# A four-layer graph network: the second part's loop written out, and ELU computed from rows scaled once on VectorE

## What was changed

- `ticks` no longer has a loop: every tick is written out with constant graph numbers.
- L1's end: VectorE scales the attended rows once from PSUM into `rl` (one pass of 128x512, the row factor broadcast), which also frees the bank for the next transposes (`rows_scaled`); ScalarE takes one Exp of 128x512 from `rl`; VectorE computes max(rl, 0) + x1 and then adds min(Exp, 1). The eight activations of 128x128 are gone.
- The small memsets on VectorE (`carry`) are gone from the second part.
- The order and the lags of the stages on all four engines are new; the deepest lag is still 5.

```diff
--- before.py
+++ after.py
@@ -132,7 +132,7 @@
         a_src_dst = keep[:, KEEP["a_src"][0]:KEEP["a_dst"][1]]
         bias_z, bias_r, bias_h = sb("bias_z", [1]), sb("bias_r", [1]), sb("bias_h", [1])
         minus_half = sb("minus_half", [NT])
-        carrier = sb("carrier", [12])
+        carrier = sb("carrier", [1])
         BY_SCALAR = (3,)
         stats = [sb(f"stats{i}", [NT, 6]) for i in range(4)]
         moments = [sb(f"moments{i}", [NT, 2]) for i in range(4)]
@@ -185,11 +185,11 @@
         x1_done = norm_done[0]
         (shift_chain, x1_turned, x1_copied, projection_ready, projection_copied, near_ready,
          scores_ready, shifts_ready, exps_ready, probs_ready, probs_turned,
-         probs_copied, attended_ready, row_inv_ready, elu_exp_ready, elu_relu_ready, elu_ready,
+         probs_copied, attended_ready, row_inv_ready, rows_scaled, elu_exp_ready, elu_ready,
          x2pre_ready) = sems(
             "shift_chain x1_turned x1_copied projection_ready projection_copied near_ready "
             "scores_ready shifts_ready exps_ready probs_ready probs_turned probs_copied "
-            "attended_ready row_inv_ready elu_exp_ready elu_relu_ready elu_ready x2pre_ready")
+            "attended_ready row_inv_ready rows_scaled elu_exp_ready elu_ready x2pre_ready")
         (x2_hi_ready, x2_lo_ready, x2_turned, x2_copied, u_ready, u_copied, g_ready, g_copied,
          y_ready) = sems(
             "x2_hi_ready x2_lo_ready x2_turned x2_copied u_ready u_copied g_ready g_copied y_ready")
@@ -259,17 +259,11 @@
             def tick(t, odd):
                 for stage, lag, *args in order:
                     b = t - lag
-                    if not isinstance(b, int) or 0 <= b < B:
+                    if 0 <= b < B:
                         turn[0] = (odd + lag) % 2
                         stage(b, *args)
             deepest = max(lag for stage, lag, *args in order)
-            first = deepest + 3 + (B - deepest - 3) % 2
-            for t in range(first):
-                tick(t, t % 2)
-            with eng.Fori(first, B, 2) as t:
-                tick(t, first % 2)
-                tick(t + 1, (first + 1) % 2)
-            for t in range(B, B + deepest):
+            for t in range(B + deepest):
                 tick(t, t % 2)
 
         block = ctx.enter_context(nc.Block())
@@ -460,8 +454,7 @@
 
             def prob_turns(b):
                 wait(pe, probs_ready, b * NT + NT)
-                wait(pe, elu_exp_ready, b)
-                wait(pe, elu_relu_ready, b)
+                wait(pe, rows_scaled, b)
                 prob_turn(0)
                 prob_turn(1)
 
@@ -554,10 +547,10 @@
                                   start=(j == 0), stop=(j == NT - 1))
                 last.then_inc(gathered_ready, 1)
 
-            ticks(pe, ((x2_turn, 4), (adj_square, 2), (x1_turn, 1), (pair_means, 5), (pair_row, 5),
-                   (pair_sums, 5), (weigh, 4), (prob_turns, 2), (prob_turn_2, 2), (twice, 4),
-                   (prob_turn_3, 2), (project, 1), (attend, 2, 0), (attend, 2, 1),
-                   (attend, 2, 2), (near_row, 1), (attend, 2, 3), (gather, 5), (once, 3)))
+            ticks(pe, ((twice, 4), (prob_turn_3, 2), (project, 1), (attend, 2, 0), (near_row, 1),
+                   (gather, 5), (once, 3), (pair_means, 4), (x2_turn, 3), (attend, 2, 1),
+                   (pair_sums, 4), (pair_row, 4), (attend, 2, 2), (attend, 2, 3),
+                   (adj_square, 1), (x1_turn, 0), (weigh, 3), (prob_turns, 1), (prob_turn_2, 1)))
 
 
         @block.scalar
@@ -657,21 +650,10 @@
                 wait(act, probs_turned, b * NT + j + 1)
                 copy(probT[:, j, :], (A0, A2, A1, A2)[j][:, :]).then_inc(probs_copied, 1)
 
-            def elu_parts(b, func, dst, done):
-                wait(act, row_inv_ready, b + 1)
-                wait(act, attended_ready, b + 1)
+            def elu_exp(b):
+                wait(act, rows_scaled, b + 1)
                 wait(act, x2pre_ready, b)
-                for t in range(NT):
-                    last = nc.scalar.activation(dst[:, t, :], A0[:, t * D:(t + 1) * D], func,
-                                                scale=row_inv[:, t:t + 1])
-                last.then_inc(done, 1)
-
-            def elu_exp(b):
-                elu_parts(b, ACT.Exp, ex, elu_exp_ready)
-
-            def elu_relu(b):
-                elu_parts(b, ACT.Relu, rl, elu_relu_ready)
-
+                nc.scalar.activation(ex[:, :, :], rl[:, :, :], ACT.Exp).then_inc(elu_exp_ready, 1)
 
             def x2_high(b):
                 wait(act, norm_done[1], b + 1)
@@ -725,13 +707,13 @@
                 wait(act, x4pre_ready, b + 1)
                 nc.scalar.activation(sgN[:, :, :], tiles(C0), ACT.Tanh, scale=0.25).then_inc(tanh_ready, 1)
 
-            ticks(act, ((elu_relu, 2), (sigmoid, 5), (elu_exp, 2), (line_exps, 1, 0), (u_cols, 3),
-                   (line_exps, 1, 1), (x2_cols, 3), (line_exps, 1, 2), (line_exps, 1, 3),
-                   (normed, 4, 0), (normed, 4, 1), (g_rows, 3), (x1_cols, 0), (normed, 4, 2),
-                   (normed, 4, 3), (prob_cols, 1, 0), (prob_cols, 1, 1), (prob_cols, 1, 2),
-                   (edge_exp, 4, 0), (prob_cols, 1, 3), (edge_exp, 4, 1), (edge_exp, 4, 2),
-                   (edge_exp, 4, 3), (adj2_rows, 1), (projected, 0), (shares, 4),
-                   (normalise, 5, 3), (x2_high, 2)))
+            ticks(act, ((line_exps, 1, 1), (u_cols, 3), (x2_cols, 3), (line_exps, 1, 2), (line_exps, 1, 3),
+                   (normed, 4, 0), (normed, 4, 1), (elu_exp, 2), (normed, 4, 2), (x1_cols, 0),
+                   (normed, 4, 3), (g_rows, 3), (prob_cols, 1, 0), (prob_cols, 1, 1),
+                   (prob_cols, 1, 2), (edge_exp, 4, 0), (edge_exp, 4, 1), (edge_exp, 4, 2),
+                   (edge_exp, 4, 3), (prob_cols, 1, 3), (projected, 0), (shares, 4),
+                   (x2_high, 2), (normalise, 5, 3), (adj2_rows, 1), (sigmoid, 4),
+                   (line_exps, 0, 0)))
 
 
         @block.vector
@@ -827,7 +809,8 @@
 
             def row_moments(b, i):
                 wait(dve, norm_chain[i], 2 * b + 1)
-                carry(i)
+                if not isinstance(b, int):
+                    carry(0)
                 for t in range(NT):
                     last = nc.vector.bn_aggr(moments[i][:, t, :], stats[i][:, t, :])
                 last.then_inc(norm_chain[i], 1)
@@ -957,7 +940,6 @@
             def scores(b):
 
                 wait(dve, near_ready, b + 1)
-                carry(5)
                 for t in range(NT):
                     last = nc.vector.tensor_tensor_reduce(state[:, t, :], A2[:, :], mask[:, t, :], 1.0, MASKED,
                                                           ALU.add, ALU.max, row_max[:, t:t + 1])
@@ -985,9 +967,20 @@
 
             def row_inverse(b):
                 wait(dve, probs_ready, b * NT + NT)
+                nc.vector.reciprocal(row_inv[:, :], row_sum[:, :]).then_inc(row_inv_ready, 1)
+
+            def scaled_rows(b):
+
+                wait(dve, attended_ready, b + 1)
+                wait(dve, row_inv_ready, b + 1)
                 wait(dve, elu_exp_ready, b)
-                wait(dve, elu_relu_ready, b)
-                nc.vector.reciprocal(row_inv[:, :], row_sum[:, :]).then_inc(row_inv_ready, 1)
+                tt(rl[:, :, :], tiles(A0), row_inv[:, :].unsqueeze(2).to_broadcast([P, NT, D]),
+                   ALU.mult).then_inc(rows_scaled, 1)
+
+            def elu_relu(b):
+                wait(dve, rows_scaled, b + 1)
+                wait(dve, norm_done[1], b)
+                stt(x2pre[:, :, :], rl[:, :, :], 0.0, one(b), ALU.max, ALU.add).then_inc(elu_ready, 1)
 
             def last_group(b, part):
 
@@ -1001,12 +994,8 @@
             def elu_residual(b):
 
                 wait(dve, elu_exp_ready, b + 1)
-                wait(dve, elu_relu_ready, b + 1)
-                wait(dve, norm_done[1], b)
-                stt(rl[:, :, :], ex[:, :, :], 1.0, rl[:, :, :], ALU.min, ALU.add).then_inc(elu_ready, 1)
                 wait(dve, elu_ready, b + 1)
-                tt(x2pre[:, :, :], rl[:, :, :], one(b), ALU.add).then_inc(x2pre_ready, 1)
-
+                stt(x2pre[:, :, :], ex[:, :, :], 1.0, x2pre[:, :, :], ALU.min, ALU.add).then_inc(x2pre_ready, 1)
 
             def pair_spread(b):
 
@@ -1030,7 +1019,6 @@
                 wait(dve, norm_done[2], b + 1)
                 wait(dve, p_ready, b)
                 wait(dve, pair_means_ready, b)
-                carry((11, 10)[q])
                 for t in range(NT):
                     last = nc.vector.tensor_tensor_reduce(product[:, q, t, :], of_graph(x3N)[:, t, :],
                             (a_i_row, a_j_row)[q][:, :], 1.0, 0.0, ALU.mult, ALU.add, pq_cols[:, t, q:q + 1])
@@ -1048,7 +1036,6 @@
             def edge_scores(b, j):
 
                 wait(dve, normed_ready, b * NT + j + 1)
-                carry(6 + j)
```

(24 more changed lines are left out.)

## What the kernel has to compute

```python
x = _layernorm(x + L0(x, adj, adj, ...))   # 5 gated recurrent steps: messages adj @ h, gates z, r, candidate
x = _layernorm(x + L1(x, adj, W, a_src, a_dst))
x = _layernorm(x + L2(x, adj, adj, weight_1))  # sum over k of adj^k @ x @ W_k, k = 0..3
x = _layernorm(x + L3(x, a, adj, adj))

def L1(x, adj, W, a_src, a_dst):           # the layer whose end the change touches
    h = jnp.einsum('bnf,fo->bno', x, W)
    e = leaky_relu((h @ a_src)[:, :, None] + (h @ a_dst)[:, None, :], 0.2)
    e = jnp.where(adj + eye == 0, -1e9, e)
    attn = jax.nn.softmax(e, axis=-1)
    return jax.nn.elu(jnp.einsum('bij,bjo->bio', attn, h))

def L3(x, a, gamma, beta):                 # edge scores, normalised over the whole 512x512 matrix
    e = (x @ a_i)[:, :, None] + (x @ a_j)[:, None, :]
    e = (e - mean(e)) * rsqrt(var(e) + 1e-14) * gamma + beta
    alpha = jax.nn.softmax(leaky_relu(e, 0.2), axis=1)
    return jax.nn.sigmoid(jnp.einsum('bij,bjd->bid', alpha, x))
```

## Where the time went without the edit

| what | value |
|---|---|
| median of 3 runs | 1021.08 us (1017.89 to 1023.52) |
| profiled execution, its own time | 1023.81 us |
| span of its trace | 1022.0 us |
| mean granted TensorE clock | 0.965 |
| TensorE matmul busy | 934.6 us (91%) |
| TensorE weight load busy (overlaps) | 794.7 us (78%) |
| VectorE busy | 836.6 us (82%) |
| ScalarE busy | 694.8 us (68%) |
| GpSimd busy | 93.4 us (9%) |

### One profiled run, no edit

One profiled execution on the slowest core, in us unless ns is written; L12 is line 12 of the kernel. 1 busy time (PEld: TensorE's weight loads), 2 busy tenths in 40 slices (PEclk: granted clock), 3 DMA queues, 4 the chain that ended last, 5 costly groups with the idle time before them and its releaser, 6 DMA issues.

```text
span 1022.0 us, 16898 instructions
## 1 busy us (share of the span) xinstructions
PE 934.6 (91%) x5206; PEld 794.7 (78%) x5206; DVE 836.6 (82%) x2671; ACT 694.8 (68%) x1351; POOL 93.4 (9%) x100
## 2 busy tenths in 40 slices
PE   4999999999999999999996999999998989899762
PEld 3888888888888888888884588888887888788652
DVE  4788888888888888888886668999987969798753
ACT  3666666666666666666663668899986969788434
POOL 0000000000000000000000011211121111121110
PEclk9999999999999999999997999999998989999985
DMA  8000000000010000100000000000000000000000
GB/s 334 1 0 0 0 21 21 0 1 0 10 31 0 0 0 10 41 1 0 0 0 10 11 22 12 21 22 22 22 21 21 21 19 23 1 32 12 11 12 21
DMA packets 8552, 20.68 MB, mean 20 GB/s; under 512 B 944, under 2 KB 944, under 8 KB 7984
## 3 DMA queue, kind: packets, MB, share of 16 engines
q1 hardware_dynamic: 8496, 20.06, 5.3%
HBM read 11.67 MB, written 4.19 MB: 16 GB/s over the span
## 4 chain that ended last, share of the span: by engine, by line
PE 75%; DVE 13%; issue 8%; ACT 3%; DMA 1%; DVEq 0%; POOL 0%; POOLq 0%; SPq 0%; ACTq 0%
PE bank L336 7%; PE bank L337 7%; PE bank L339 7%; PE bank L553 6%; PE bank L368 5%; PE bank L370 5%; PE bank L369 5%; PE bank L522 5%; PE bank L482 5%; PE bank L331 4%; PE bank L329 4%; PE bank L330 4%; PE bank L344 3%; PE bank L457 3%; DVE work L864 2%
## 5 line engine op out<-in xcount | busy, mean ns | idle before, releaser
L336 PE MATMUL bank<-adjT_hi,hN 128*128 128x512 f32 x384 | 152.8, 398 | 11.9 <-DVE adjT_lo L744 11.2
L337 PE MATMUL bank<-adjT_lo,hN 128*128 128x512 f32 x384 | 151.2, 394 | 0.0
L1098 POOL TENSOR_TENSOR rstd<-var_eps,minus_half 128x4 f32<-128x4 f32 x64 | 64.6, 1016 | 774.4 <-DVE var_eps L839 765.2
L595 ACT ACTIVATE work<-bank,bias_r 128x512 f32<-128x512 f32 x80 | 55.2, 690 | 109.3 <-PE bank L370 109.3
L339 PE MATMUL bank<-adjT_hi,hN 128*128 128x512 f32 x384 | 103.5, 391 | 0.0
L336 PEld LDWEIGHTS bank<-adjT_hi,hN 128*128 128x128 f32 x384 | 73.2, 191 | 27.5 <-issue 12.2
L566 ACT ACTIVATE mT_hi<-bank 128x512 fp32r<-128x512 f32 x80 | 48.0, 599 | 57.7 <-PE bank L339 57.7
L337 PEld LDWEIGHTS bank<-adjT_lo,hN 128*128 128x128 f32 x384 | 73.3, 191 | 14.9
L339 PEld LDWEIGHTS bank<-adjT_hi,hN 128*128 128x128 f32 x384 | 72.6, 189 | 15.3
L553 PE MATMUL bank<-yN,edge 128*128 128x128 f32 x512 | 66.0, 292 | 19.1 <-ACT yN L720 19.1
L553 PEld LDWEIGHTS bank<-yN,edge 128*128 128x128 f32 x512 | 64.3, 208 | 19.6 <-ACT yN L720 19.6
(11 more groups left out here) (163 smaller groups left out, 2356.7 us busy)
## 6 DMA issues: line engine op xcount, KB each, us to landing
state<-x_tr SPq DMA_DIRECT2D x16, 256.0 KB, 2.8
x1N<-x_all SPq DMA_DIRECT2D x16, 256.0 KB, 2.3
out<-x_all SPq DMA_DIRECT2D x16, 256.0 KB, 2.0
x_all<-x_nat SPq DMA_DIRECT2D x3, 1024.0 KB, 14.7
adjT<-adj_tr SPq DMA_DIRECT2D x2, 512.0 KB, 5.7
edge<-adj_nat SPq DMA_DIRECT2D x1, 1024.0 KB, 10.9
x_all<-x_nat SPq DMA_DIRECT2D x1, 768.0 KB, 9.1
work<-temp_pack SPq DMA_DIRECT2D x1, 512.0 KB, 8.9
```

What stands on the lines that cost most here:

```text
L336: mm(psum, xN_hi[:, j, :], aT_hi[:, j, :], start=(j == 0), stop=False)
L337: mm(psum, xN_hi[:, j, :], aT_lo[:, j, :], start=False, stop=False)
L1098: nc.gpsimd.tensor_tensor(rstd[i][:, :], var_eps[i][:, :], minus_half[:, :], ALU.pow).then_inc(rstd_ready[i], 1)
```

## On the chip

The edit saved 4.5% of the run time.

| kernel | median | range |
|---|---|---|
| before | 1020.84 us | 1017.89 to 1023.52 |
| changed | 974.96 us | 973.92 to 977.03 |

The ratio is 0.9554 (95% interval 0.9522 to 0.9585), 45.9 us less.

What follows compares the result with a forecast made beforehand. It took TensorE, VectorE and ScalarE as nearly full, with TensorE's 22.8 us as a steady tick's floor. 1021.1 - 19.4 (loop) - 3 (order) = 998.7 us, drain counted as zero; predicted 998.5 us, range 986 to 1009 us.

Steps and rivals of the forecast that it cites:

- The loop's jumps back cost 19.4 us: Second part, six ticks after 745.55 us: three jumps back add 19.4 us over 141.7 us; straight code removes it all.
- TensorE's work stays, so a steady tick cannot fall below 22.8 us: Second part, steady ticks of 23.62 us: TensorE is busy 22.80 us of each, taken as the floor.
- The ELU trade is small: Each second-part tick: ScalarE loses 3.0 us and gains one Exp of 0.7 us; VectorE pays 0.1 us net.
- The new order wins 0.2 us a tick: Second part, about 15 ticks: the order wins 0.2 us of the 0.8 us TensorE idles per tick, 3 us in all.
- The drain counts as zero: From 930.26 us to the end, 91.7 us: rotated orders may move it some us either way, counted as zero.
- The memsets' 0.59 us a tick: Second part, VectorE: each tick loses ten memsets of 59 ns, set against a gained wide pass of 0.69 us.
- The way to the slower side: VectorE's scaling between attend and transposes delays some 16 ticks by 1.6 us: 26 us, 1028 us; slower given 0.04.

## Looking back

### Why the prediction was wrong in size

The forecast took 22.4 us off: 1021.1 - 19.4 - 3 = 998.7 us, and 974.96 us were measured, 45.9 us less than before. The 45.9 us have two main parts. Writing out the loop gives 21.1 us by itself (1000.45 us measured with that alone). The new order of the stages and the new ELU, with the memsets gone, give the other 24.8 us. For these the forecast had 3 us, and this is the term that failed. The traces of the kernel with only the loop written out and of the changed kernel show the gain in two places: a steady tick fell from 23.43 to 22.58 us, some 11 us over 13 ticks, and the drain fell from 93.0 to 77.2 us, 15.8 us (these two profiled executions lie 28.5 us apart, a little more than the medians). In the ticks, order and ELU gain only together: the new order with the old ELU has ticks of 24.07 us, the old order with the new ELU ticks of 24.17 us. In the drain the order alone gives most: 81.9 us with the old ELU.

- **The loop's jumps back cost 19.4 us.** Right: 21.1 us measured alone. The reading was ticks with a jump set against ticks without one, in the same trace. VectorE stops 3.0 to 3.1 us at each jump, with four reads by an instruction queue around each stop. The Trainium skill, in "Runtime: NRT & Kernel Launch", section "Instruction fetch mechanics", says that a taken branch whose target lies outside a two-page window has to fetch the target page by DMA before it goes on. The trace of before agrees: reads and stops fall together. In the changed kernel with the loop put back, VectorE stops 0.42 to 0.44 us at a jump and no instruction read is listed from 750 to 880 us, which fits the same rule. Why this loop needs no reads was not tested.
- **TensorE's work stays, so a steady tick cannot fall below 22.8 us.** This step failed. The tick fell to 22.58 us with TensorE busy 22.08 us in it (176.61 / 8), where it had been busy 22.80 us for the same number of matmuls a tick (168). One matmul of the attention product lasts 277 ns in both kernels, so it is how the matmuls follow on one another that changed. A bound read from the busy time was no bound.
- **The ELU trade is small: 3.0 us less and 0.7 us more on ScalarE, 0.1 us more on VectorE.** The durations were right (one Exp of 625 ns, a third wide pass of 686 ns), but neighbouring instructions overlap in the profile. From start to start the eight narrow activations take 1.99 us and the one Exp 0.52 us, so ScalarE gains 1.5 us a tick and not 2.3; VectorE's pass takes 0.61 us and ten memsets 0.11 us, so VectorE pays 0.5 us and not 0.1. The conclusion failed as well. With the new order VectorE sets the tick: it is busy 22.13 of 22.58 us and waits for nothing. The question was not how busy ScalarE is but what it delays there. With the eight narrow activations back between ScalarE's scaled passes, VectorE waits up to 1.48 us in one piece and 1.9 us a tick in all, the tick is 24.07 us, and 27.0 us are lost. Seven idle activations of 1.40 us put in that place, all else unchanged, brought 14.2 us of it back and made the tick 23.20 us, so about half of the loss is ScalarE's time there. By the traces the other half of the longer tick is a matter of place: both passes of the old ELU's sum wait for ScalarE, while the new one has a pass that VectorE can run meanwhile.
- **The new order wins 0.2 us a tick.** With the loop's cost set aside, order and ELU took a tick from 23.43 to 22.58 us, 0.85 us, over 13 ticks some 11 us. The order was treated as a way to win a share of TensorE's idle time; with the old ELU it makes the tick 0.64 us longer (24.07 us).
- **The drain counts as zero.** This was the largest single term that was left out: 91.9 us became 77.2 us. The order gives most of that, since with the old ELU it is 81.9 us already, and in the old order with the new ELU it stays at 91.7 us. In the drain of before, VectorE stands in the residual sum of one graph, waiting for TensorE's last products and the tanh, ahead of the next graph's x3 normalisation in its list; in the new order that normalisation comes first. The same wait in the two drains (kernel before from 930 us, changed kernel from 895 us; total, times, longest):

```profile
DVE x4pre L1077 <- ACT sgN L726: 21.9, 4, 8.4
```

```profile
DVE x4pre L1064 <- ACT sgN L708: 7.7, 1, 7.7
```

It goes with the order and not with the ELU: 7.7 us in the new order with the old ELU too, 21.8 us with only the loop written out, 21.0 us in the old order with the new ELU.

The third last graph's product with the edge weights took 5.48 us in the kernel before, behind 4.25 us in which TensorE had waited, and 3.84 us in the changed one, behind 1.93 us. The granted clock was 0.76 from 960 to 967 us in the one and 1.00 from 921 to 926 us in the other:

```profile
960.80 5.48 PE bank L553 x32
```

```profile
921.59 3.84 PE bank L546 x32
```

- **The memsets' 0.59 us a tick.** Too much: putting them back made the tick 0.11 us longer, and the kernel about 2.9 us slower, which is not clear of noise.
- **The way to the slower side** was an ordering in which the scaling pass delays the tick by 1.6 us. It did not come with the order of the change, but the risk was real: the same pass put into the old order made the tick 0.74 us longer and the kernel 21.5 us slower than without it. In the traces, which lie 16.1 us apart, the 13 ticks account for 13.0 us and the stretch ahead of them for 4.4 us, while the drain is 1.3 us shorter; the stretch ahead was not isolated.

### What to carry to other kernels

In a software pipeline whose engines run fixed lists, an operation's price is the wait it causes behind it, so an exchange of work between engines and the order of the lists have to be judged together: here, in the steady ticks, the new order alone lost (24.07 us against 23.43), the new ELU alone lost (24.17 us), and both together won (22.58 us). Price the drain of a new order by itself, by asking which waits in it belong to one graph and hold up the next; here the drain was 14.7 of 49.9 us. Do not take a floor for a tick from the busy time of an engine that still waits: TensorE's 22.80 us were undercut, while VectorE's busy time (22.10 us before, 22.13 us after) lay below the new tick of 22.58 us.

### What the runs showed of the hardware that was not expected

- The cost of a jump back in a two-tick loop differed between two kernels: VectorE stopped 3.0 to 3.1 us, with four instruction reads around each stop, in one of them, and 0.42 to 0.44 us with no such read in the other. The stretch of six ticks with three jumps took 19.4 us more than six ticks without in the first; in the second a tick with a jump took 0.5 us more than one without.
- Durations in the profile overlap between neighbours, so a price is better read from start to start. A memset of 128x1 that the profile shows with 59 ns lengthened a tick by 11 ns when it stood between VectorE's wide passes: in a tick of before, the next wide pass starts 0.62 us after the last with a memset between, and 0.61 us after it in the changed kernel without. Four activations of 128x128, shown with 374 ns each, take 1.00 us together (768.01 to 769.01 us with the old ELU in the new order).
